# Inverse roots of two layer normalisations: one power on GpSimd instead of a guess and three Newton rounds on VectorE

**Trace summary.** One profiled execution on the slowest core, in us unless ns is written; L12 is line 12 of the kernel. 1 busy time (PEld: TensorE's weight loads), 2 busy tenths in 40 slices (PEclk: granted clock), 3 DMA queues, 4 the chain that ended last, 5 costly groups with the idle time before them and its releaser, 6 DMA issues.

```text
span 303.4 us, 24577 instructions
## 1 busy us (share of the span) xinstructions
PE 293.0 (97%) x10536; PEld 189.4 (62%) x10536; DVE 191.3 (63%) x815; ACT 108.4 (36%) x609; POOL 10.2 (3%) x38
## 2 busy tenths in 40 slices
PE   7799999999999999999999999999999999999993
PEld 4456666666666666666666666666666666666552
DVE  1144567566666766766676667666766766676675
ACT  2233333333333333333333333333333333333310
POOL 1000000000000000000000000000000000000000
PEclk9899999999999999999999999999999999999999
DMA  7500000000000000000000000000000000000000
GB/s 198 221 2 6 15 13 5 13 11 9 9 9 0 9 9 9 9 9 9 8 1 9 9 9 9 9 9 0 9 9 9 9 9 9 9 0 13 13 14 17
DMA packets 5640, 5.62 MB, mean 19 GB/s; under 512 B 624, under 2 KB 5232, under 8 KB 5488
## 3 DMA queue, kind: packets, MB, share of 16 engines
q1 hardware_dynamic: 5184, 4.53, 4.9%
q10 hardware_dynamic: 432, 0.72, 0.6%
HBM read 3.15 MB, written 2.10 MB: 17 GB/s over the span
## 4 chain that ended last, share of the span: by engine, by line
PE 94%; DVE 2%; issue 1%; DMA 1%; ACT 0%; DVEq 0%
PE warm_ps L215 33%; PE pre_even L215 14%; PE pre_odd L215 14%; PE down_ps L215 9%; PE gate_ps L215 7%; PE mix_ps L215 7%; PE up_ps L215 7%; PE x1T_ps L215 3%; DMA wc<-w_chain 1%; DVE rs L435 0%; ACT h L182 0%; DVE rs L442 0%; DVE stats L412 0%; DVE gt L473 0%; DVE mv L418 0%
## 5 line engine op out<-in xcount | busy, mean ns | idle before, releaser
L215 PE MATMUL warm_ps<-warm 128*32 128x448 bf16 (+3 forms) x2032 | 186.8, 353 | 1.8 <-DVE warm L502 1.3
L182 ACT ACTIVATE h<-pre_even 128x8 f32<-128x8 f32 x256 | 45.4, 177 | 93.7 <-PE pre_even L215 93.7
L182 ACT ACTIVATE h<-pre_odd 128x8 f32<-128x8 f32 x256 | 45.4, 177 | 87.5 <-PE pre_odd L215 87.5
L215 PE MATMUL pre_even<-h,wc 128*32 128x8 f32 x2040 | 64.4, 187 | 0.6 <-ACT h L182 0.3
L215 PEld LDWEIGHTS pre_even<-h,wc 128*32 128x32 f32 x2040 | 41.4, 108 | 37.1 <-ACT h L182 3.5
L215 PE MATMUL pre_odd<-h,wc 128*32 128x8 f32 x2048 | 64.1, 186 | 0.3
L215 PEld LDWEIGHTS pre_odd<-h,wc 128*32 128x32 f32 x2048 | 41.0, 108 | 36.7 <-ACT h L182 3.0
L215 PEld LDWEIGHTS warm_ps<-warm 128*32 128x32 bf16 x2032 | 60.9, 100 | 4.3 <-issue 2.4
L435 DVE SCALAR_TENSOR_TENSOR rs<-rs 128x1 f32<-128x1 f32 x192 | 42.2, 220 | 6.8
L473 DVE SCALAR_TENSOR_TENSOR gt<-th,gate_ps 128x384 f32<-128x384 f32 x31 | 17.2, 554 | 34.8 <-ACT th L188 34.8
L215 PE MATMUL down_ps<-wd,hid 128*32 128x128 f32 x768 | 38.1, 271 | 0.5 <-DVE hid L477 0.5
(11 more groups left out here) (79 smaller groups left out, 249.1 us busy)
## 6 DMA issues: line engine op xcount, KB each, us to landing
out<-y SPq DMA_DIRECT2D x32, 64.0 KB, 1.5
x_sb<-x_t SPq DMA_DIRECT2D x1, 1920.0 KB, 10.7
wgu_int<-w_gate_up ACTq DMA_DIRECT2D x1, 384.0 KB, 4.6
wc<-w_chain SPq DMA_DIRECT2D x1, 257.0 KB, 3.6
wd_int<-w_down ACTq DMA_DIRECT2D x1, 192.0 KB, 6.3
x_sb<-x_t ACTq DMA_DIRECT2D x1, 128.0 KB, 3.8
wo<-w_out SPq DMA_DIRECT2D x1, 128.0 KB, 4.0
bo_rows<-bo_row SPq DMA_DIRECT2D x1, 64.0 KB, 5.7
```

What stands on the lines that cost most here:

```text
L182: nc.scalar.activation(h[:, parity, i * BATCH:(i + 1) * BATCH], pre[parity][:, i * BATCH:(i + 1) * BATCH], TANH).then_inc(h_ready, 1)
L215: last = mm(out[c:c + WIDE], weights[:, c:c + WIDE], moving, start=start, stop=stop, skip_group_check=True)
```

**Old kernel.**

| what | value |
|---|---|
| median of 3 runs (lowest, highest) | 305.13 us (304.57, 306.76) |
| profiled execution, its time | 305.11 us |
| profiled execution, its span | 303.4 us |
| mean granted TensorE clock | 0.994 |
| TensorE matmul busy | 293.0 us, 97% |
| VectorE busy | 191.3 us, 63% |
| ScalarE busy | 108.4 us, 36% |
| GpSimd busy | 10.2 us, 3% |

**Computes.**

```python
def _layernorm(x, axis=-1, eps=1e-05):
    m = jnp.mean(x, axis=axis, keepdims=True)
    v = jnp.var(x, axis=axis, keepdims=True)
    return (x - m) / jnp.sqrt(v + eps)

u = jnp.einsum('bsd,nd->bsn', x, Wi) + bi
sp = jnp.einsum('bsd,nd->bsn', x, Ws) + bs
def step(state, inp):                       # scanned over the 512 positions
    u_t, sp_t = inp
    state = jnp.tanh(state @ A.T + u_t @ B.T) + sp_t
    y_t = state @ C.T
    return (state, y_t)
attn = jnp.einsum('bsn,dn->bsd', ys, Wo) + bo
x = _layernorm(x + attn)
# ffn: integer weights, times 1/127; 384 hidden columns
h = jax.nn.silu(gate) * up
x = _layernorm(x + down)
```

**Patch.** VectorE adds EPS to the variance and signals GpSimd, which raises the sum to the power -0.5 and signals back; VectorE then writes the normalised block. Half, guess and six Newton operations leave VectorE. GpSimd takes the roots in the order in which VectorE makes the variances, between its copies of x, and has one new constant column. In the tail, the hand-made interleaving of the two roots goes.

```diff
-        rs = sb("rs", [BLK, 2, 3])
+        rs = sb("rs", [BLK, 2, 2])
+        minus_half = sb("minus_half", [BLK, 1])
...
@@ gpsimd
+            nc.gpsimd.memset(minus_half[:], -0.5).then_inc(half_ready, 1)
+            def inverse_root(root, n):
+                pool.wait_ge(var_ready, root)
+                nc.gpsimd.tensor_tensor(rs[:, n, 1:2], rs[:, n, 0:1], minus_half[:],
+                                        ALU.pow).then_inc(root_ready, 1)
...
-            with nc.gpsimd.Fori(1, NBLK // 2) as j:
-                copy_x(j * 2, 0)
-                copy_x(j * 2 + 1, 1)
+            def period(k, parity):
+                copy_x(k + 1, 1 - parity)
+                inverse_root(2 * k - 2, 0)
+                inverse_root(2 * k - 1, 1)
+            copy_x(2, 0)
+            inverse_root(1, 0)
+            with nc.gpsimd.Fori(1, NBLK // 2 - 1) as j:
+                period(j * 2, 0)
+                period(j * 2 + 1, 1)
+            period(LAST - 1, 0)
+            for root, n in ((2 * LAST - 2, 0), (2 * LAST - 1, 1), (2 * LAST, 0), (2 * LAST + 1, 1),
+                            (2 * LAST + 2, 1)):
+                inverse_root(root, n)
@@ vector
-            def ln_root(n, at):
-                at = ln_guess(n, ln_half(n, ln_moments(n, at)))
-                for _ in range(NEWTON):
-                    at = ln_improve(n, ln_square(n, at))
-                return at
+            def ln_var(n, before):
+                dve.wait_ge(dve_step, before)
+                nc.vector.tensor_scalar(rs[:, n, 0:1], mv[:, n, 1:2], EPS, None, ALU.add).then_inc(var_ready, 1)
+            def ln_out(dst, v, n, root, done):
+                dve.wait_ge(root_ready, root)
+                nc.vector.tensor_scalar(dst, v, mv[:, n, 0:1], rs[:, n, 1:2], ALU.subtract,
+                                        ALU.mult).then_inc(done, 1)
...
             def norm1(k, parity):
                 dve.wait_ge(mix_ready, k + 1)
                 v = mix_ps[:, 0:D]
-                ln_out(x1[:, parity, :], v, 0, ln_root(0, ln_stats(v, 0)), x1_ready)
+                ln_var(0, ln_moments(0, ln_stats(v, 0)))
+                ln_out(x1[:, parity, :], v, 0, root1(k), x1_ready)
...
@@ vector, behind the loop
-            first = ln_guess(0, ln_half(0, ln_moments(0, ln_stats(v, 0))))
-            first = ln_improve(0, ln_square(0, first))
...
+            ln_var(0, ln_moments(0, ln_stats(v, 0)))
             dve.wait_ge(down_ready, LAST)
             w = down_ps[:, 0:D]
+            second = ln_moments(1, ln_stats(w, 1))
+            ln_out(x1[:, 1, :], v, 0, root1(LAST), x1_ready)
+            ln_var(1, second)
             copy_x1T(LAST)
-            second = ln_improve(1, second)
-            second = ln_improve(1, ln_square(1, second))
             dve.wait_ge(y_stored[0], 16 * (NBLK // 2 - 1))
-            ln_out(y[:, 0, :], w, 1, second, y_ready)
+            ln_out(y[:, 0, :], w, 1, root2(LAST - 1), y_ready)
```

More of the change, by code:

```diff
@@ L32 @@
 SCALE = 1.0 / 127.0
-RSQRT_MAGIC = 0x5F3759DF - 0x40000000 - 0x00400000
-NEWTON = 3
 X_CHUNKS = [(0, 2 * BLK), (2 * BLK, SEQ * BATCH)]
@@ L125, in post_ln_recurrent_block @@
         dve_step = sem("dve_step")
+        var_ready, root_ready = sem("var_ready"), sem("root_ready")
+        half_ready = sem("half_ready")
         LAST = NBLK - 1
@@ L167, in _ @@
             pool.wait_ge(x_loaded[1], 16)
-            with nc.gpsimd.Fori(1, NBLK // 2) as j:
-                copy_x(j * 2, 0)
-                copy_x(j * 2 + 1, 1)
+            pool.wait_ge(half_ready, 1)
+            def period(k, parity):
[11 more added lines that the diff above has]
+                inverse_root(root, n)
         @block.scalar
@@ L405, in signal @@
                 return Counter.at
-            def scratch(n):
-                return mv[:, n, 0:1], mv[:, n, 1:2], rs[:, n, 0:1], rs[:, n, 1:2], rs[:, n, 2:3]
             def ln_stats(v, n):
@@ L418, in ln_moments @@
                 return signal(nc.vector.bn_aggr(mv[:, n, :], stats[:, n, :]))
-            def ln_half(n, before):
-                mean, var, nh, r, t = scratch(n)
+            def ln_var(n, before):
                 dve.wait_ge(dve_step, before)
[L423 to L448, removed]
-            def ln_root(n, at):
-                at = ln_guess(n, ln_half(n, ln_moments(n, at)))
-                for _ in range(NEWTON):
-                    at = ln_improve(n, ln_square(n, at))
-                return at
-            assert NEWTON == 3
@@ L457, in _, with root1 @@
-            LN_OPS = 4 + 2 * NEWTON
+                nc.vector.tensor_scalar(rs[:, n, 0:1], mv[:, n, 1:2], EPS, None, ALU.add).then_inc(var_ready, 1)
[3 more added lines that the diff above has]
+                                        ALU.mult).then_inc(done, 1)
+            LN_OPS = 2
+            def root1(k):
+                return 2 * k if not isinstance(k, int) or k else 1
@@ L459, in norm1, with root2 @@
+            def root2(k):
+                return 2 * k + 3 if not isinstance(k, int) or k < LAST else 2 * LAST + 2
             def norm1(k, parity):
@@ L496, in norm2 @@
                 v = down_ps[:, 0:D]
-                root = ln_root(1, ln_stats(v, 1))
+                ln_var(1, ln_moments(1, ln_stats(v, 1)))
                 if stored is not None:
                     dve.wait_ge(y_stored[parity], stored * 16)
-                ln_out(y[:, parity, :], v, 1, root, y_ready)
+                ln_out(y[:, parity, :], v, 1, root2(k), y_ready)
             nc.vector.memset(warm[:], 0.0).then_inc(warm_ready, 1)
@@ L557, in _ @@
             v = mix_ps[:, 0:D]
-            first = ln_guess(0, ln_half(0, ln_moments(0, ln_stats(v, 0))))
-            first = ln_improve(0, ln_square(0, first))
-            first = ln_square(0, first)
+            ln_var(0, ln_moments(0, ln_stats(v, 0)))
             dve.wait_ge(down_ready, LAST)
             w = down_ps[:, 0:D]
[L563 to L570, removed]
-            second = ln_improve(1, ln_square(1, second))
-            second = ln_square(1, second)
+            second = ln_moments(1, ln_stats(w, 1))
+            ln_out(x1[:, 1, :], v, 0, root1(LAST), x1_ready)
+            ln_var(1, second)
             copy_x1T(LAST)
-            second = ln_improve(1, second)
-            second = ln_improve(1, ln_square(1, second))
             dve.wait_ge(y_stored[0], 16 * (NBLK // 2 - 1))
-            ln_out(y[:, 0, :], w, 1, second, y_ready)
+            ln_out(y[:, 0, :], w, 1, root2(LAST - 1), y_ready)
             gated = [last_gated(0), last_gated(1)]
```

**Predicted.** The prediction took TensorE, busy for 97% of the span, to set the loop's time, so only the tail gains: 305.13 - 1.0 (last root) - 0.2 (rest of the tail) = 303.9 us, range 302.9 to 305.4.

**Effect.** Run time stayed within half a per cent, down by 0.4%.

| what | before | after |
|---|---|---|
| median (lowest, highest), 20 runs each | 305.26 us (303.27, 306.76) | 303.55 us (301.96, 305.51) |
| ratio, with its 95% interval | | 0.996 (0.9944 to 0.9975) |
| profiled execution, its time | 305.11 us | 304.31 us |
| profiled execution, its span | 303.4 us | 302.3 us |

The change makes the kernel faster by 0.4%, 1.2 us with 0.8 to 1.7 us as the interval (0.004, 0.0025 and 0.0056 of 305.26).

The account below looks back on a forecast made before the run.

Parts of the forecast that it names:

- The loop is worth nothing: In the loop: x is ready 0.49 us before TensorE's fixed-order transposition, so removing VectorE work there gains nothing.
- How long the root's path may be: In the loop: the root's path stays covered while shorter than 1.73 + 0.49 = 2.22 us.
- a path of 2.4 us: Strongest way to slower: 0.2 us lost in some 30 periods, tail 0.6 us longer, about 312 us; chance of over 1% slower 0.10.
- The last root: In the tail, with nothing beside it: 0.75 us replaces 1.79 us, gaining about 1.0 us.
- The rest of the tail: Last block's first normalisation 0.1 to 0.3 us sooner, VectorE's queue clearer by about 0.1 us; entered as 0.2 us.
- the two terms: The tail's forecast gains: about 1.0 us from the last root and 0.2 us from the rest of the tail.

**Why the prediction was right.**

The forecast was 303.9 us, in a range of 302.9 to 305.4 and within 1% of before; the kernel went from 305.26 to 303.55 us, a ratio of 0.996 (0.9944 to 0.9975), or 1.2 us. The main cause: the root of the very last normalisation has nothing beside it and ends the kernel, and it takes 0.88 us with GpSimd's power instead of 1.79 us with guess and Newton rounds. The stretch behind the loop, from the feed-forward of the last block but one to the end, fell by 1.26 us in all (11.15 to 9.89 us); with that one root alone moved it fell to 10.34 us.

- **The loop is worth nothing.** The prediction said so because TensorE runs in a fixed order and the normalised block x was complete 0.49 us before TensorE came to transpose it. The runs show it: two transpositions far apart in the loop lie 157.07 us apart in both kernels, though VectorE lost 82 us of busy time, and with the loop's 61 roots alone moved the kernel took 1.0012 (0.9982 to 1.0042) of its time before.
- **How long the root's path may be.** The prediction allowed 2.22 us from the variance operation to the writing of x, the Newton rounds' 1.73 us plus the 0.49 us to spare. The runs lie on either side of that limit and agree with it: with two more powers ahead of each root the path was 1.85 us and the loop did not move; with three more it was 2.37 us and each period from 68 us on grew by 0.20 us. For a path of 2.4 us the prediction also named a time, about 312 us, from 0.2 us in each of some 30 periods and 0.6 us in the tail. The kernel with three more powers took 312.09 us, but that close a match is partly luck: the loop lost 5.0 us over the 25 periods that can be read, and the tail 2.1 us instead of 0.6 us. The last root's part was 0.64 us, as forecast; another 0.55 us came ahead of the last transposition and 0.88 us between it and the last statistics, which the prediction had left out.
- **The last root.** The prediction took 0.15 us for the addition, 0.4 us for a power and 0.1 us for each of two hand-overs, 0.75 us in all, and so about 1.0 us gained. The 0.4 us and the 0.1 us were guesses: no row of the trace before showed either. Measured were a power of 0.55 us and hand-overs of 0.08 and 0.10 us, 0.88 us in all, and 0.91 us gained. The power was estimated too low, but the sum suffers little, since the 1.79 us that it replaces were read from the trace.
- **The rest of the tail.** The prediction expected 0.1 to 0.3 us from the first normalisation of the last block, held back by the warm-up matmuls queued ahead of its transposition, and about 0.1 us from a clearer queue on VectorE; it entered the two together as 0.2 us. Measured were 0.28 us and 0.07 us. That the warm-up matmuls hold the transposition back is shown: with three of their eight groups left out, the changed kernel's stretch behind the loop fell by another 0.62 us (9.89 to 9.27 us), and that of the kernel before did not change (11.15 to 11.14 us).

So the two terms missed by 0.1 us and 0.15 us on opposite sides, and that they nearly cancel is luck; the terms themselves are the right ones. The larger fall between the medians (1.7 us) lies at the edge of the interval of the ratio; the traces show 1.26 us.

**What to carry to other kernels.**

Before counting what a cheaper operation saves, find each place where its result is awaited: 61 of the 64 roots here were ready before TensorE came for what they led to, and the time lay in the few behind the loop, where the chain of work is bare. Fillers (the warm-up matmuls) sized to cover a wait become the wait when the work beside them gets shorter, so resize them with the change: here five groups instead of eight were worth another 0.6 us. Put a result on another engine only where the schedule has room for that engine's operation and two hand-overs; the room is measured by lengthening the path in steps until the time moves, here between 1.85 and 2.37 us.

**What the runs showed of the hardware.**

A power on GpSimd took 0.565 us for one column of 128 partitions, 1.02 us for 4, 2.91 us for 16 and 10.55 us for 64, which is about 0.4 us plus 0.16 us for each column. For one column a row it is the shorter way in this kernel: 0.88 us with the addition and both hand-overs, against the 1.79 us that half, guess and three Newton rounds took on VectorE. For a wide tile it would not be, by an estimate: 128 columns would take about 21 us by these prices, while eight VectorE operations would take about 3.3 us at the 0.41 us that VectorE's writing of a block of 128 columns took in the kernel before. No run timed the Newton rounds on more than one column, or a power on VectorE.

The Trainium skill, in GPSIMD Engine Reference, section "Elementwise — side-by-side cycle accounting", gives 4497 ns for an addition of 2048 columns on GpSimd, about 2.6 cycles an element. No run here timed an addition on GpSimd. By an estimate from that figure an addition costs 2.2 ns a column; the power's measured 159 ns a column is some 70 times that, so the page's figure for an addition cannot be used to price a power.

Hand-overs between VectorE and GpSimd took 0.08 us there and 0.10 us back in the changed kernel's last root. With only that root on GpSimd the one there took 0.16 us, after 28.7 us in which GpSimd had nothing to do. For comparison, the hand-over from VectorE's x to its transposition on TensorE took 0.06 us in the kernel before (294.87 to 294.93).
